# Routed up projection of a mixture of experts: weights stationary, tokens of both tiles moving

**Trace summary.** The page is one execution under the profiler, slowest core; times in us unless marked ns, Lnnn a source line. Parts: engine busy times, 40 slices in busy tenths (PEclk is TensorE's granted clock), DMA queues, the critical chain, the costliest instruction groups (busy, mean ns, idle before and its releaser), DMA issues. The chain is left out here.

```text
span 1287.6 us, 23741 instructions
## 1 busy us (share of the span) xinstructions
PE 1191.3 (93%) x5685; PEld 933.0 (72%) x5686; DVE 853.8 (66%) x2457; ACT 495.2 (38%) x1087; POOL 570.0 (44%) x844
## 2 busy tenths in 40 slices
PE   4699999999999999838999999999999999999996
PEld 3577777777777777626778777787777778788784
DVE  8488888888888888754565555656556665555653
ACT  4455555555555555413232323323233332222321
POOL 0022222222222222234666665666566566666564
PEclk9799999999999999968999999999999999999998
DMA  4366454454545444326666575655757666566654
GB/s 153 97 168 145 132 132 131 133 131 132 132 131 132 132 132 131 84 75 163 110 148 117 99 155 105 149 112 100 158 100 194 160 151 111 104 110 104 106 107 74
DMA packets 115059, 162.24 MB, mean 126 GB/s; under 512 B 22880, under 2 KB 72096, under 8 KB 113504
## 3 DMA queue, kind: packets, MB, share of 16 engines
q0 software_dynamic: 35616, 74.08, 31.8%
q1 hardware_dynamic: 78128, 87.93, 24.0%
q10 hardware_dynamic: 1296, 0.01, 0.1%
HBM read 73.28 MB, written 55.18 MB: 100 GB/s over the span
## 5 line engine op out<-in xcount | busy, mean ns | idle before, releaser
L388 POOL DMA_INDIRECT lists<-entry,place x128 | 133.9, 1046 | 414.0 <-DVE place L792 382.9
L202 PE MATMUL bank<-wup_hi,xt_hi 128*128 128x512 f32 x680 | 272.2, 400 | 5.6 <-issue 2.3
L202 PE MATMUL bank<-wup_lo,xt_hi 128*128 128x512 f32 x680 | 270.7, 398 | 0.0
L420 POOL DMA_INDIRECT out_rows<-yb,sid x140 | 226.9, 1621 | 83.5 <-DVE yb L967 58.6
L406 POOL DMA_INDIRECT xg<-h_rows,gid x140 | 143.0, 1022 | 146.7 <-PE bank L1166 86.0
L209 PE MATMUL bank<-wup_hi,xt_lo 128*128 128x512 f32 x680 | 192.7, 405 | 0.0
L612 ACT ACTIVATE sg<-bank 128x256 f32<-128x256 f32 x138 | 52.9, 383 | 301.0 <-PE bank L209 300.7
L954 DVE TENSOR_TENSOR z<-sg,bank 128x256 f32<-128x256 f32 x138 | 58.0, 421 | 157.0 <-ACT sg L612 157.0
L202 PEld LDWEIGHTS bank<-wup_hi,xt_hi 128*128 128x128 f32 x680 | 128.9, 189 | 42.6 <-issue 10.2
L202 PEld LDWEIGHTS bank<-wup_lo,xt_hi 128*128 128x128 f32 x680 | 128.9, 190 | 30.3
L202 PE MATMUL bank<-wdn_hi,zt_hi 128*128 128x512 f32 x340 | 148.3, 436 | 0.0
(11 more groups left out here) (197 smaller groups left out, 1949.3 us busy)
## 6 DMA issues: line engine op xcount, KB each, us to landing
x<-x1p SPq DMA_DIRECT2D x256, 64.0 KB
x<-x1p SPq DMA_DIRECT2D x256, 63.8 KB
wraw<-in_Wup SPq DMA_DIRECT2D x11, 1024.0 KB, 5.9
xraw<-in_x SPq DMA_DIRECT2D x32, 256.0 KB, 2.6
xbase<-in_x SPq DMA_DIRECT2D x32, 256.0 KB
h_rows<-hrow SPq DMA_DIRECT2D x128, 64.0 KB
out_rows<-orow SPq DMA_DIRECT2D x32, 256.0 KB, 2.0
wdraw<-in_Wdn SPq DMA_DIRECT2D x11, 512.0 KB, 7.9
```

The costliest lines, as they stand in the source:

```text
L202: r = pe.matmul(dst, lhs[a if data_moves else 0], rhs[0 if data_moves else a], start=n == 0 and a == 0, stop=False)
L388: pool.indirect_dma_start(out=lists, out_offset=bass.IndirectOffsetOnAxis(ap=place[:, par, k:k + 1], axis=0), in_=entry[:, par, k, :], in_ ...
L420: pool.indirect_dma_start(out=out, out_offset=bass.IndirectOffsetOnAxis(ap=sid[:, u, :], axis=0), in_=yb[:, u, :], in_offset=None, compute ...
```

**Starting point.**

| | before |
|---|---|
| time, median of 3 (lowest to highest) | 1290.88 us (1289.37 to 1291.14) |
| time of the profiled execution | 1289.31 us |
| span of the profile | 1287.6 us |
| TensorE busy, matmuls | 1191.3 us, 93% |
| TensorE busy, weight loads | 933.0 us, 72% |
| VectorE / ScalarE / GpSimd busy | 853.8 / 495.2 / 570.0 us |
| scalings of a tile's result (line 967), two per job | 138, so 69 jobs |
| transposes of tokens, routed part (line 1166) | 560, mean 275 ns |
| granted TensorE clock, 640 to 1280 us | 1.00 of full speed |

**Computes.**

```python
scores = sigmoid(x @ gate_w.T) + bias
topk_w, topk_idx = lax.top_k(scores, 4)
...
g = einsum('th,eih->eti', x, Wg)      # I = 256
u = einsum('th,eih->eti', x, Wu)
z = silu(g) * u
zw = z * cw.T[:, :, None]
out = einsum('eti,ehi->th', zw, Wd)
out = out + silu(x @ Sg.T) * (x @ Su.T) @ Sd.T
```

**Patch.** In the routed part, the up projection takes a block of 128 weight columns as stationary operand and the turned tokens of both tiles, 256 columns, as moving operand. The result is z's block c with its rows on the partitions, for both tiles, which is the layout that the down projection wants; the four transposes of z in a job and their copies out of PSUM go. Gate and up parts of block c come to two banks of PSUM, each with 12 matmuls, so that a job has 48 matmuls of 256 columns for the up projection where there were 24 of 512. The high and low parts of z are taken from z in SBUF. The transposes of the next job's tokens stand together between the up and the down projection, and the down projection goes block by block of z. The order of some weight splits (`w(...)`) moves with it. The first part of the kernel is as it was.

```diff
@@ -185,7 +185,7 @@
                  "logits_done sig_ready mask_ready prefix_done place_ready zt_t zt_hi zt_lo down_done "
                  "o_ready h_written0 h_written1 o_written0 o_written1 scattered0 scattered1 "
                  "lists_loaded count_done table_ready ids_ready logit_ready "
-                 "gather_id b_gathered0 b_gathered1 b_xt_t b_xt_hi b_xt_lo b_up b_sg b_z b_zt_t b_zt_hi b_zt_lo "
+                 "gather_id b_gathered0 b_gathered1 b_xt_t b_xt_hi b_xt_lo b_gate b_up b_sg b_z b_zt_hi b_zt_lo "
                  "b_down b_y scatter_id b_added0 b_added1 landed_pool landed_act landed_dve landed_pe landed_sp").split()
         S = {n: sem(n) for n in names}
 
@@ -607,25 +607,24 @@
                     for c in chunks if ahead is not None else ():
                         weights_hi(ahead, 1 - b, c)
 
-                def gate(u):
-                    act.wait_ge(S["b_up"], j * 2 + (u + 1))
-                    act.activation(sg[:, u, :], bank[u][:, 0:I], ACT.Sigmoid).then_inc(S["b_sg"], 1)
-
-                def z_in(u):
-                    act.wait_ge(S["b_zt_t"], j * 2 + (u + 1))
-                    act.activation(zt[0][:, u].rearrange("p c t -> p (c t)"), bank[2 + u][:, 0:I], ACT.Copy).then_inc(S["b_zt_hi"], 1)
+                def gate(c):
+                    act.wait_ge(S["b_gate"], j * 2 + (c + 1))
+                    act.activation(sg[:, c, :], bank[2 * c][:, 0:JOB], ACT.Sigmoid).then_inc(S["b_sg"], 1)
+
+                def z_in(c):
+                    act.wait_ge(S["b_z"], j * 2 + (c + 1))
+                    act.activation(zt[0][:, :, c, :], z[:, c, :].rearrange("p (u t) -> p u t", u=2), ACT.Copy).then_inc(S["b_zt_hi"], 1)
 
                 gate(0)
                 w(0)
                 z_in(0)
                 w(1)
                 gate(1)
-                turned_in(j + 1, 0)
                 w(2)
                 z_in(1)
-                w(3)
-                turned_in(j + 1, 1)
-                w(4, 5)
+                for u in range(2):
+                    turned_in(j + 1, u)
+                w(3, 4, 5)
 
             def first_job(i, first, b):
                 job(first, i + 2, b)
@@ -937,8 +936,6 @@
                                   xt[0][:, u].rearrange("p c t -> p (c t)").bitcast(F32), ALU.subtract).then_inc(S["b_xt_lo"], 1)
 
 
-            dve.memset(tsum[:], 0.0).then_inc(S["b_zt_lo"], 2)
-
             dve.memset(yb[:].rearrange("p u h -> p (u h)"), 0.0).then_inc(S["b_y"], 2)
             for u in range(2):
                 turned_in(0, u)
@@ -949,16 +946,16 @@
                     for c in chunks if ahead is not None else ():
                         weights_lo(ahead, 1 - b, c)
 
-                def glu(u):
-                    dve.wait_ge(S["b_sg"], j * 2 + (u + 1))
-                    dve.tensor_tensor(z[:, u, :], sg[:, u, :], bank[u][:, 0:I], ALU.mult).then_inc(S["dve_step"], 1)
-                    dve.wait_ge(S["dve_step"], j * 2 + (count[0] + u + 1))
-                    dve.tensor_tensor(z[:, u, :], z[:, u, :], bank[u][:, I:2 * I], ALU.mult).then_inc(S["b_z"], 1)
-
-                def z_in(u):
-                    dve.wait_ge(S["b_zt_hi"], j * 2 + (u + 1))
-                    dve.tensor_tensor(zt[1][:, u].rearrange("p c t -> p (c t)"), bank[2 + u][:, 0:I],
-                                      zt[0][:, u].rearrange("p c t -> p (c t)").bitcast(F32), ALU.subtract).then_inc(S["b_zt_lo"], 1)
+                def glu(c):
+                    dve.wait_ge(S["b_sg"], j * 2 + (c + 1))
+                    dve.tensor_tensor(z[:, c, :], sg[:, c, :], bank[2 * c][:, 0:JOB], ALU.mult).then_inc(S["dve_step"], 1)
+                    dve.wait_ge(S["b_up"], j * 2 + (c + 1))
+                    dve.wait_ge(S["dve_step"], j * 2 + (count[0] + c + 1))
+                    dve.tensor_tensor(z[:, c, :], z[:, c, :], bank[2 * c + 1][:, 0:JOB], ALU.mult).then_inc(S["b_z"], 1)
+
+                def z_in(c):
+                    dve.wait_ge(S["b_zt_hi"], j * 2 + (c + 1))
+                    minus(zt[1][:, :, c, :], z[:, c, :].rearrange("p (u t) -> p u t", u=2), zt[0][:, :, c, :]).then_inc(S["b_zt_lo"], 1)
 
                 def weighted(u):
 
@@ -972,14 +969,12 @@
                 z_in(0)
                 w(1)
                 glu(1)
-                turned_in(j + 1, 0)
-                w(2)
                 z_in(1)
-                w(3)
+                for u in range(2):
+                    turned_in(j + 1, u)
                 weighted(0)
-                turned_in(j + 1, 1)
                 weighted(1)
-                w(4, 5)
+                w(2, 3, 4, 5)
 
             def first_job(i, first, b):
                 at = dve.value_load(table[0:1, bass.ds(i, 1), 1], min_val=0, max_val=(E - 1) * COLS)
@@ -1171,36 +1166,41 @@
                 turn_in(0, u)
 
             def job(j, ahead, b):
-                pe.wait_ge(S["b_zt_lo"], j * 2 + 2)
+                tokens = [x.rearrange("p u c t -> p c u t") for x in xt]
+
+                def up_turned(col):
+                    return [([w[:, c, col:col + P] for w in wup[b]], [x[:, c] for x in tokens], True) for c in range(HC)]
+
                 if ahead is not None:
                     pe.wait_ge(S["w_lo"], ahead * (HC + IC))
-                pe.wait_ge(S["b_xt_hi"], j * 2 + 1)
-                hi_passes(pe, bank[0][:], up(0, b))
-                pe.wait_ge(S["b_xt_lo"], j * 2 + 1)
-                lo_passes(pe, bank[0][:], up(0, b)).then_inc(S["b_up"], 1)
                 pe.wait_ge(S["b_xt_hi"], j * 2 + 2)
-                hi_passes(pe, bank[1][:], up(1, b))
-                pe.wait_ge(S["b_z"], j * 2 + 1)
-                turn_z(0, bank[2]).then_inc(S["b_zt_t"], 1)
-                pe.wait_ge(S["b_xt_lo"], j * 2 + 2)
-                lo_passes(pe, bank[1][:], up(1, b)).then_inc(S["b_up"], 1)
-
-                turn_in(j + 1, 0)
-
-                pe.wait_ge(S["b_y"], j * 2 + 1)
-                pe.wait_ge(S["b_zt_hi"], j * 2 + 1)
-                hi_passes(pe, bank[6][:], down(0, b))
-                pe.wait_ge(S["b_zt_lo"], j * 2 + 3)
-                lo_passes(pe, bank[6][:], down(0, b)[:1], last=False)
-                pe.wait_ge(S["b_z"], j * 2 + 2)
-                turn_z(1, bank[3]).then_inc(S["b_zt_t"], 1)
-                turn_in(j + 1, 1)
-                lo_passes(pe, bank[6][:], down(0, b)[1:]).then_inc(S["b_down"], 1)
-                pe.wait_ge(S["b_y"], j * 2 + 2)
-                pe.wait_ge(S["b_zt_hi"], j * 2 + 2)
-                hi_passes(pe, bank[7][:], down(1, b))
-                pe.wait_ge(S["b_zt_lo"], j * 2 + 4)
-                lo_passes(pe, bank[7][:], down(1, b)).then_inc(S["b_down"], 1)
+                for c in range(IC):
+                    for n, done in enumerate(("b_gate", "b_up")):
+                        dst = bank[2 * c + n][:, 0:JOB].rearrange("p (u t) -> p u t", u=2)
+                        terms = up_turned(I * n + P * c)
+                        for k, (lhs, rhs, _) in enumerate(terms):
+                            for a in range(2):
+                                pe.matmul(dst, lhs[a], rhs[0], start=k == 0 and a == 0, stop=False)
+                        if c == 0 and n == 0:
+                            pe.wait_ge(S["b_xt_lo"], j * 2 + 2)
+                        for k, (lhs, rhs, _) in enumerate(terms):
+                            r = pe.matmul(dst, lhs[0], rhs[1], start=False, stop=k == HC - 1)
+                        r.then_inc(S[done], 1)
+
+                for u in range(2):
+                    turn_in(j + 1, u)
+
+                for c in range(IC):
+                    for u in range(2):
+                        if c == 0:
+                            pe.wait_ge(S["b_y"], j * 2 + (u + 1))
+                        pe.wait_ge(S["b_zt_hi"], j * 2 + (c + 1))
+                        for a in range(2):
+                            pe.matmul(bank[6 + u][:], zt[0][:, u, c, :], wdn[b][a][:, c, :], start=c == 0 and a == 0, stop=False)
+                        pe.wait_ge(S["b_zt_lo"], j * 2 + (c + 1))
+                        r = pe.matmul(bank[6 + u][:], zt[1][:, u, c, :], wdn[b][0][:, c, :], start=False, stop=c == IC - 1)
+                        if c == IC - 1:
+                            r.then_inc(S["b_down"], 1)
 
             def first_job(i, first, b):
                 job(first, i + 2, b)
```

**Predicted.** TensorE's issue time was taken to bound the routed part: a job of 6.10 + 2.80 + 0.83 = 9.73 us instead of 9.83, 7 to 9 us less over 69 jobs, so 1282 us, range 1252 to 1312.

**After the run.** The edit saved 2.6% of the run time.

| | before | after |
|---|---|---|
| time, median | 1290.73 us (8 runs) | 1256.3 us (8 runs, 1254.31 to 1261.44) |
| ratio | 1 | 0.9738, 95% interval 0.9724 to 0.9751 |
| span of the profile | 1287.6 us | 1256.3 us |
| PE (matmuls) busy | 1191.3 us | 1154.2 us |
| PEld (weight loads) busy | 933.0 us, 72% | 996.4 us, 79% |

The kernel is 34 us faster, 2.6%. The time is inside the range of the prediction, but the gain is four times the one forecast.

A forecast was written before the change was run, and what follows sets the result against it.

The forecast's parts named there:

- TensorE bounds: Routed part: TensorE sets the time, busy 631.95 of 640 us at full clock, with VectorE, ScalarE and GpSimd having time to spare.
- the price of the doubled weight loads: Routed up projection: 0.020 us fixed per matmul, so 48 of 256 columns take 6.10 us a job against 5.60.
- proportional to the columns instead, it ends near 1250 us: Rival for up matmuls: the 0.020 us goes by columns, kernel near 1250 us; no chance of its own given.
- The weight load fits: Routed up projection: a weight load takes 0.112 us and fits under the 0.127 us of a 256-column matmul.
- The case of 0.138 us: Rival: loads not hidden behind 256 columns, matmuls 0.138 us apart, job +0.4 us, kernel near 1318 us; slower overall 0.28.
- The size of the transposes: Routed job: four transposes of z go, about 0.48 us; the eight left take 0.80 to 0.95 us together.
- Fewer changes between short and long matmuls: Routed job: two places where short and long matmuls alternate go, so eight transposes may take 0.80 to 0.95 us.
- the chain behind z: Routed job: one product and two copies stay hidden, block 1 having over 2 us of transposes and down matmuls.
- pace below TensorE: Routed part: GpSimd and its DMAs pace below TensorE; no size given.

**Why the prediction missed the size, and what of its mechanism held.**

The prediction was 1282 us, 9 us under the kernel before; measured were 1256.3 us, 34 us under it.

**What made the kernel faster.** Four transposes of z went from TensorE's program in each of 69 jobs, and TensorE bounds the routed part (its matmuls are busy for 591.74 of 600 us). A usual job (the median over the jobs of a trace) takes 9.27 us where it took 9.84. With four transposes of the identity put behind those of the tokens it took 9.72 us, so 0.45 of the 0.57 us, 0.11 us each and 31 us over 69 jobs, is the transposes' own time. In the whole kernel those four cost 23.4 us (1279.71 us against 1256.3), because 6.4 us of the changed kernel's waits (told below) went as the jobs grew longer. With four transposes of z back in their old places, their results unread, it took 1288.26 us: 32 of the 34 us, waits of the transposes for z among them.

**The step that failed** was the price of the doubled weight loads: "the remaining 0.020 us looks like a fixed cost of each matmul". The distance of 0.233 us between 512-column matmuls was split into 0.213 us for the columns at 2.4 GHz and a rest that was charged to each matmul. That made 0.127 us for 256 columns and 0.50 us more per job. The trace after shows 0.117 us, so 5.61 us for 48 against 5.60 for 24 before. The rest scales with the columns: 0.456 ns per column at either size. With the loads of the old kernel doubled and nothing else changed the time rose from 1291.45 to 1298.02 us, 0.10 us per job and not 0.50. The job was forecast at 9.73 us and measured at 9.27. This term, 6.10 us forecast against 5.61, is 0.49 us off, which is the whole of the 0.46 missing; the eight transposes of the tokens, 0.83 us in the sum and 0.87 measured, erred by 0.04 the other way. The prediction named the right alternative ("proportional to the columns instead, it ends near 1250 us") and gave it too little weight: one spacing, at one size, can't tell a fixed cost from one that goes by columns.

The Trainium skill, page "TensorE: Matmul & The Clock Gate", section "Back-to-back issue gap", has a small constant per matmul too: 262 cycles for 256 columns and 518 for 512 as the isolated gap. For a stream of weight loads and matmuls, as it runs here, the same section has about 131 ns at 512 columns. Here float32r matmuls stand 0.117 and 0.233 us apart, about 280 and 560 cycles at 2.4 GHz, and the measurement decides: they meet neither figure of the page. By its constant of 6 cycles the doubling would have been nearly free (an estimate from that figure: 24 x 6 cycles, 0.06 us per job), and so it was; but the extra that the runs show over one column per cycle, 24 and 48 cycles, grows with the columns.

**What held.**

- *TensorE bounds.* Its matmuls are busy for 99% of the routed stretch before and after, with the clock at 1.00 of full speed.
- *The weight load fits.* The 0.112 us read from the router's short matmuls was taken as the floor of a weight load. With the old kernel's up matmuls cut into 320 and 192 columns a pair took 0.261 us where columns alone would make 0.233, and the kernel 1333.85 us instead of 1291.45: the 192 columns took about 0.11 us and not 0.088. At 256 columns the columns, 0.117 us, are just above that floor. The case of 0.138 us, with the kernel slower at 1318 us, did not come.
- *The size of the transposes.* Forecast at 0.48 us for the four of z, measured at 0.45; the eight of the tokens were forecast at 0.80 to 0.95 us, and they take 0.87 (what the job of 9.28 us leaves beside 5.61 for the up matmuls and 12 x 0.233 for the down ones).

**What held by luck.** Fewer changes between short and long matmuls were credited with up to 0.12 us of the saving (eight transposes at 0.83 us, where 1.43 less 0.48 leaves 0.95). The alternation costs nothing: the job was as long with the four transposes in two pairs among long matmuls (9.74 us) as in one group (9.72). About as much as was credited came from a wait that the prediction didn't see; it had read that wait as time of the transposes (12 x 0.11 us make 1.31 of the 1.43 us).

**The rest of the shorter job, 0.12 us.** Before, the high part of the second tile's z came out of PSUM by ScalarE's copy (L616) just when that tile's down projection was due. TensorE, its loads and that copy before:

```profile
912.62 0.48 PE L202 MATMUL bank<-wdn_hi,zt_hi 128*128 128x512 f32 x1
...
913.16 0.40 PE L202 MATMUL bank<-wdn_hi,zt_hi 128*128 128x512 f32 x1
...
913.63 0.40 PE L209 MATMUL bank<-wdn_hi,zt_lo 128*128 128x512 f32 x1
...
913.86 0.38 PE L1023 MATMUL bank<-ident,z 128*128 128x128 f32 x2
...
914.29 0.38 ACT L616 ACTIVATE zt_hi<-bank 128x256 fp32r<-128x256 f32 x1 [0.79 <-PE bank L1023]
...
914.44 0.48 PE L209 MATMUL bank<-wdn_hi,zt_lo 128*128 128x512 f32 x1
...
914.78 0.19 PEld L202 LDWEIGHTS bank<-wdn_hi,zt_hi 128*128 128x128 f32 x1 [0.18 <-issue]
...
915.12 0.39 PE L202 MATMUL bank<-wdn_lo,zt_hi 128*128 128x512 f32 x1
```

The load at 914.78 starts 0.11 us after the copy has ended (914.67), and so it does in each of the 69 jobs. Three matmuls behind a group of transposes take 915.12 - 914.44 = 0.68 us from the first start to the third there, and 913.16 - 912.62 = 0.54 us where nothing holds them up; the difference is 0.13 to 0.14 us in every job, 9 us in all. The profile gives this wait no name ("issue"), so that it is the copy's is read from the constant distance. The transposes of z themselves weren't held up (913.86 is 0.23 us behind 913.63), though their loads waited 17.2 us in 71 places for VectorE's z. No run took this wait alone away, but both kernels with four transposes put back lack it, since nobody reads their results, and their usual jobs are 9.72 and 9.73 us, 0.11 to 0.12 under the 9.84 before.

**What was given back.** 0.57 us in 67 jobs (from the second job's start to the last one's) is 38 us, and that stretch shrank from 667.64 to 634.69 us, 33. The kernel before lost 8.4 us of it to jobs longer than its usual 9.84 us, a little at every change of expert; the changed one loses 13.6 us over its usual 9.27, nearly all around 950 to 1045 us, where weight loads are issued 21 to 40 us apart instead of up to 74, as experts have two or four jobs and not eight. The prediction had the chain behind z hidden throughout ("should stay hidden"); there it isn't. VectorE and TensorE in the changed kernel:

```profile
950.59 1.29 DVE L935 TENSOR_TENSOR xt_lo<-bank,xt_hi 128x512 fp32r<-128x512 f32 x2
956.39 0.75 DVE L964 TENSOR_SCALAR yb<-bank,all_lists 128x512 f32<-128x512 f32 x1 [4.52 <-DMA out_rows<-yb,sid]
957.76 0.75 DVE L964 TENSOR_SCALAR yb<-bank,all_lists 128x512 f32<-128x512 f32 x1 [0.62 <-DMA out_rows<-yb,sid]
959.98 0.42 DVE L951 TENSOR_TENSOR z<-sg,bank 128x256 f32<-128x256 f32 x1 [1.47 <-issue]
```

```profile
958.30 1.21 PE L1161 MATMUL bank<-ident,xg 128*128 128x128 f32 x8
961.45 0.47 PE L1199 MATMUL bank<-wdn_hi,zt_hi 128*128 128x512 f32 x1 [1.94 <-ACT zt_hi L616]
```

VectorE scales the last job's result only after an earlier one's addition to the output has landed. It waits 4.52 us for that, and what stands behind it in its program, the product for this job's z, comes at 959.98, after 1.47 us more for which the profile names no wait. TensorE then waits 1.94 us for the high part of z. The job is 12.84 us long. Over the routed part TensorE waits 3.7 us in 4 places for the high part of z, where the kernel before had only its 0.14 us in each job.

As much goes to the gathered tokens, where the prediction had GpSimd and its DMAs "pace below TensorE": 6.8 us in 8 places, 3.1 of them at the start as in the kernel before, which had no other. The largest, in a job of 11.94 us:

```profile
1043.57 0.65 PE L1161 MATMUL bank<-ident,xg 128*128 128x128 f32 x4 [1.85 <-DMA xg<-h_rows,gid]
```

In the routed part VectorE's waits for the additions to the output grew from 26.6 us in 22 places to 76.4 us in 50. With four transposes more per job in one group they were 49.2 us in 26. That the additions and the gathers land late because the experts' weights stream at the same time (a load of 1 MB took 7.6 us in the median after, 5.9 before) was read from the trace and not tried; nor was the changed order of the weight splits.

**What to carry to other kernels.**

Which operand is stationary also decides in which layout the product comes out; where TensorE bounds and the next matmul wants the other layout, swapping the operands removes the transposes, and it was nearly free here with 256 columns on the moving side, because a float32r weight load needs 0.11 us and 256 columns take 0.117. Under that size the load sets the pace: 192 columns took as long as about 240 would have (an estimate, 0.11 us at 0.456 ns per column). Don't divide what is left of a job by the number of its short instructions, either: look whether a wait is in it. Don't split a spacing that was read at one size into a part per column and a fixed part; find a second size first, or price both readings and let the chances show them.

**What the runs showed of the hardware that was not expected.**

- float32r matmuls at full clock stood 0.233 us apart with 512 moving columns, 0.15 with 320 (read from the loads), 0.117 with 256, each with a weight load of its own: 0.456 ns per column, not the 0.417 of one column per cycle at 2.4 GHz, and a fixed part of 0.004 us at most.
- With 32 and 16 columns they stood 0.112 us apart, and a pair of 320 and 192 took 0.261 us instead of the 0.233 of its columns. The explanation that fits all of them is a floor of 0.11 us set by the float32r weight load of 128 columns, though the profile gives each load 0.19 us of busy time: loads overlap, and their busy time isn't their cost. The floor isn't that of every short matmul: two bf16 matmuls of 16 columns in the first part, each with its load, start 0.04 us apart.
- A float32 transpose of 128 x 128 cost 0.11 us of TensorE's time in a group or in a pair among long matmuls, though the profile gives it a mean of 275 ns.
- Cutting a matmul of 512 columns into two of 256 with the same stationary tokens, loaded twice, cost 0.003 to 0.004 us: 0.10 us of a job, 6.6 us of the kernel.
- A weight load that waited for a copy on ScalarE started 0.11 us after the copy had ended, in each of the 69 jobs of the kernel before.
